# Causal attention: late keys of the diagonal blocks masked after the exponential by VectorE, in place of before it by PE

## What was changed

The mask matmul after each diagonal score block is left out, so late keys get an exponential of their raw score. After the last exponential of a diagonal block, VectorE takes the minimum of the block of four heads (128 x 4 x 128) with `open_keys`, which is 0 at late keys and 1e30 elsewhere, in place; the value matmul of that block waits for it. The minimum is a new step, "z", put into the order two steps behind the block's last S, or right before its W. The masks of the scores for the maxima stay on PE.

```diff
+def zeroed_behind(order):
+    scores = [at for at, what in enumerate(order) if what == "S"]
+    weighs = [at for at, what in enumerate(order) if what == "W"]
+    out = list(order)
+    for n, (j, half) in reversed(list(enumerate(VALUE_UNITS))):
+        if half == j // TB:
+            last = max(u for u, unit in enumerate(SCORE_UNITS) if unit[0:2] == (j, half))
+            out.insert(min(scores[last] + 3, weighs[n]), "z")
+    return "".join(out)
+ZEROED = [zeroed_behind(order) for order in ORDERS]
...
                             mm = pe.matmul(slot[:, y * w:y * w + w], k6[:, head, j * P:j * P + P], q6[:, head, hi - w:hi],
-                                           start=True, stop=not diag)
-                            if diag:
-                                mm = pe.matmul(slot[:, y * w:y * w + P], ident_b[:], mask_b[:, 1, :], start=False, stop=True)
+                                           start=True, stop=True)
...
                     def weigh(n):
...
+                        if half == j // TB:
+                            pe.wait_ge(a.zeroed, Q * ST + j + 1)
...
-                    walk(ORDERS[x], steps)
+                    steps["z"] = lambda j: zero_late(Q, x, j)
+                    walk(ZEROED[x], steps)
+
+                def zero_late(Q, x, j):
+                    dve.wait_ge(a.act_rd, Q * RDQ + READS[x][LAST_SCORE[VALUE_UNITS.index((j, j // TB))]])
+                    block = probs[:, j % 2, :, j * P:j * P + P]
+                    dve.tensor_tensor(block, block, open_keys[:].unsqueeze(1).broadcast_to([P, QH, P]), ALU.min).then_inc(a.zeroed, 1)
...
+                dve.tensor_scalar(open_keys[:], mask_f[:, 1, :], 1e30, None, ALU.add).then_inc(c.open, 1)
```

More of the change, by code:

```diff
@@ L152, in attention_stage @@
         mask_f = sb("mask_f", [P, 2, P])
-        mask_b = sb("mask_b", [P, 2, P], BF16)
+        mask_b = sb("mask_b", [P, P], BF16)
+        open_keys = sb("open_keys", [P, P])
         cos_sin = sb("cos_sin", [P, 2, S])
@@ L187, in attention_stage @@
         scratch = nc.dram_tensor("split_parts", (2, 3, GH, HD, S), BF16, kind="Internal").ap()
-        c = semaphores(nc, ctx, "ac", "ident rope mask cast ones ones_in vones")
+        c = semaphores(nc, ctx, "ac", "ident rope mask cast open ones ones_in vones")
         norm = semaphores(nc, ctx, "an", "x0 x1 x2 x3 stats aggr lnv rstd xn tr ev")
         a = semaphores(nc, ctx, "aa", "w0 w1 proj took swap sin rot hi rest mid lo kept0 kept1 rep00 rep01 rep10 rep11 vproj vt vtr vdone "
-                       "act_rd scores max max_rd m_ready m_in m_chain m_split va pv out")
+                       "act_rd scores max max_rd m_ready m_in m_chain m_split va pv zeroed out")
         units = ((1, 0), (0, 0), (1, 1), (0, 1))
@@ L346, in unit @@
                             if diag:
-                                mm = pe.matmul(bank[:, y * w + w - P:y * w + w], ident_b[:], mask_b[:, 0, :],
+                                mm = pe.matmul(bank[:, y * w + w - P:y * w + w], ident_b[:], mask_b[:],
                                                start=False, stop=True)
@@ L375, in scores @@
                             head = r * GH + x * QH + h + y
-                            diag = half == j // TB
                             mm = pe.matmul(slot[:, y * w:y * w + w], k6[:, head, j * P:j * P + P], q6[:, head, hi - w:hi],
-                                           start=True, stop=not diag)
-                            if diag:
-                                mm = pe.matmul(slot[:, y * w:y * w + P], ident_b[:], mask_b[:, 1, :], start=False, stop=True)
+                                           start=True, stop=True)
                         mm.then_inc(a.scores, 1)
@@ L642, in _ @@
                 dve.wait_ge(c.mask, 16)
-                dve.tensor_copy(mask_b[:], mask_f[:]).then_inc(c.cast, 1)
+                dve.tensor_copy(mask_b[:], mask_f[:, 0, :]).then_inc(c.cast, 1)
+                dve.tensor_scalar(open_keys[:], mask_f[:, 1, :], 1e30, None, ALU.add).then_inc(c.open, 1)
+                dve.wait_ge(c.open, 1)
                 for n in range(NMAX - 1):
```

## The program it belongs to

```python
q = rotary((x @ wq).reshape(b, s, 32, 16)); k = rotary(...); v = (x @ wv).reshape(...)
scores = einsum('bqhd,bkhd->bhqk', q, k) / sqrt(16)
scores = where(tril(ones(s, s)), scores, finfo.min)      # late keys are masked
out = einsum('bhqk,bkhd->bqhd', softmax(scores), v).reshape(b, s, 512)
# then out @ wo, a layernorm, a clustered dense layer, a selective scan, a mixture of LoRA experts
```

## The kernel as it stood

| what | before |
|---|---|
| time, median of 3 runs (range) | 2214.82 us (2214.18 to 2215.74) |
| the profiled execution's own time / its span | 2214.17 us / 2212.4 us |
| busy in the whole span: PE, VectorE (DVE), ScalarE (ACT), GpSimd (POOL) | 1910.1, 1679.8, 1238.7, 987.7 us |
| 140 to 740 us (attention): busy PE | 578.87 us |
| 140 to 740 us: busy VectorE | 416.78 us |
| 140 to 740 us: busy ScalarE | 359.07 us |

### Profiler output for the unedited kernel

How to read it: one execution, slowest core, us unless ns; L and a number is a source line. 1 busy time by engine, 2 the same in 40 slices (tenths; PEclk the granted TensorE clock), 3 DMA queues, 4 the chain that set the end, 5 groups by cost and what they waited for, 6 DMA issues and landing times. The chain is left out here.

```text
span 2212.4 us, 28912 instructions
## 1 busy us (share of the span) xinstructions
PE 1910.1 (86%) x7500; PEld 816.6 (37%) x7500; DVE 1679.8 (76%) x2483; ACT 1238.7 (56%) x2576; POOL 987.7 (45%) x775
## 2 busy tenths in 40 slices
PE   5899999899999749947888878888888889888995
PEld 2344444344444225523333323333333333333442
DVE  5677678567767136675999989998999989999442
ACT  2266566555665623236676665665776656556453
POOL 1000000000000001121899989997999887777321
PEclk9799999999999969968999999998999999999998
DMA  7254253352350163012300040004100241110400
GB/s 187 50 85 92 40 92 76 58 92 48 65 93 12 32 178 87 1 57 103 150 29 29 19 183 23 28 28 184 61 27 21 82 181 34 47 39 29 128 25 19
DMA packets 105514, 155.72 MB, mean 70 GB/s; under 512 B 15182, under 2 KB 69198, under 8 KB 101151
## 3 DMA queue, kind: packets, MB, share of 16 engines
q1 hardware_dynamic: 105375, 154.08, 26.1%
HBM read 119.47 MB, written 34.08 MB: 69 GB/s over the span
## 5 line engine op out<-in xcount | busy, mean ns | idle before, releaser
L1824 POOL TENSOR_TENSOR hc<-hs,work 128x512 f32<-128x512 f32 x512 | 671.8, 1330 | 137.4 <-DVE hs L2014 124.9
L1448 PE MATMUL ps<-hc,identity 128*128 128x512 f32 x1024 | 542.7, 633 | 93.5 <-POOL hc L1824 86.9
L1716 ACT ACTIVATE ps<-dts,na 128x512 f32<-128x512 f32 x512 | 346.2, 683 | 182.2 <-DVE hs L2014 180.2
L490 ACT ACTIVATE probs<-ps 128x512 f32<-128x512 f32 (+1 forms) x608 | 315.9, 578 | 230.1 <-PE ps L380 136.0
L1448 PEld LDWEIGHTS ps<-hc,identity 128*128 128x128 f32 x1024 | 185.3, 196 | 415.3 <-POOL hc L1824 257.5
L2014 DVE TENSOR_TENSOR_SCAN hs<-ps,state,dbx 128x512 f32<-128x512 f32 x256 | 318.0, 1269 | 15.7 <-ACT ps L1716 13.2
L2014 DVE TENSOR_TENSOR_SCAN hs<-ps,dbx 128x512 f32<-128x512 f32 x256 | 304.0, 1208 | 15.7 <-ACT ps L1716 7.3
L657 POOL TENSOR_TENSOR t_sin<-q_swap,cos_sin 128x512 f32<-128x512 f32 x32 | 41.6, 1300 | 601.5 <-DVE q_swap L552 601.5
L589 DVE TENSOR_REDUCE mx<-ps 128x1 f32<-128x512 f32 (+3 forms) x432 | 271.1, 665 | 32.7 <-PE ps L344 17.2
L1988 DVE TENSOR_TENSOR dbx<-ps,work 128x1024 f32<-128x1024 f32 x192 | 230.5, 1200 | 12.0 <-ACT ps L1607 12.0
L344 PE MATMUL ps<-k,q 96*128 96x512 bf16 (+3 forms) x768 | 228.5, 337 | 9.0 <-DVE mx L589 5.5
(11 more groups left out here) (200 smaller groups left out, 2484.3 us busy)
## 6 DMA issues: line engine op xcount, KB each, us to landing
work<-bc_d SPq DMA_DIRECT2D x32, 1024.0 KB, 12.7
split_parts<-parts SPq DMA_DIRECT2D x32, 384.0 KB, 5.0
k<-split_parts SPq DMA_DIRECT2D x96, 128.0 KB, 4.4
q<-split_parts SPq DMA_DIRECT2D x96, 128.0 KB, 4.4
wxr<-in_w_in SPq DMA_DIRECT2D x32, 256.0 KB, 2.8
wzr<-in_w_in SPq DMA_DIRECT2D x32, 256.0 KB, 2.6
y_d<-yo SPq DMA_DIRECT2D x32, 256.0 KB, 2.1
w<-in_w_qkv SPq DMA_DIRECT2D x8, 768.0 KB, 4.6
```

Source lines behind the costliest of these rows:

```text
L490: act.activation(probs[:, j % 2, h:h + heads, hi - w:hi], st_ps[u % SLOTS][:, 0:heads * w].rearrange("p (x n) -> p x n", x=heads), ACT.Exp ...
L1448: pe.matmul(ps[:, PY, :], keep.ident[:], hc[:, n % HC_RING, :], start=False, stop=(n == NS - 1)).then_inc(s.ys, 1)
L1716: act.activation(ps[:, PDA + DA_SLOT[n], :], dts[:, par, :], ACT.Exp, scale=col(na, m, n)).then_inc(s.da, 1)
L1824: pool.tensor_tensor(hc[:, n % HC_RING, :], hs[:, n % RING, :], bcb[:, NS + n, :], ALU.mult).then_inc(s.hc, 1)
```

## Timing with the edit

Change in run time: +3.3%.

The kernel takes 2288.88 us (2284.53 to 2292.54, 4 runs), against 2214.5 us for the kernel before beside it: a ratio of 1.0334, 95% interval 1.0319 to 1.0350. That is slower by 74 us, where 2238 us was predicted with a range up to 2268 us.

What follows compares the result with a forecast made beforehand. The prediction took PE in the attention, working in fixed order, to be held up by VectorE's reads of maxima. Its terms, +27, +11, +5 and -20 us, gave +23 us: 2238 us, 80% range 2200 to 2268 us.

Steps and rivals of the forecast that it cites:

- The tail: At each turn's end, the last minimum stands between last exponential and closing value matmul: 0.7 us in 16 turns, +11 us.
- VectorE standing still: In the attention, VectorE waits for an exponential with maxima queued behind it: +5 us by estimate.
- The time of the minima: On VectorE among the maxima, five of eight minima per turn, 55 us; half fills short gaps, so +27 us.
- the rival that VectorE's load is the loss: Theory B of the follow-up runs: VectorE is full, its 87 us of minima are themselves the loss; no chance given.
- PE's gain: In the attention, 512 mask matmuls removed from PE, at most 31 us; about two thirds come back, -20 us.

## Afterwards

### Why the direction was right and the size three times too small

The main cause is that PE's value matmuls at the end of each turn (its tail, from the closing of the maxima to the next turn's first maximum) wait for VectorE's minima. With the masks off PE and the minima done on VectorE after the exponentials (on a spare tile, so that late keys stayed unmasked), but with no value matmul waiting for one, the kernel took 2242.4 us; with only the last four diagonal blocks' value matmuls waiting it took 2289.4 us, 47 us more, which is the time of the full change (2288.9 us).

- **The tail was the step that failed.** The prediction put one minimum on the path at a turn's end, the one between the last exponential and the closing value matmul, 0.7 us in each of 16 turns, 11 us. That one term was nearly right: with this wait alone the kernel rose by 14.6 us, 0.91 us a turn. But the other minima behind the turn's last maximum (three by the order of steps; the prediction counted two) got no cost there, because VectorE idles, and the waits for them cost another 32.4 us, on average 0.68 us each (32.4 / 48). VectorE was free, but not in time: PE takes its work in a fixed order, so a value matmul held for its minimum also holds the scores behind it, these hold the next exponential, and that one the next minimum. In one tail the holds are 1.61, 0.80 and 1.00 us, and this tail is 9.78 us long, against 7.25 us before the change and 6.46 us with the minima in it and no value matmul waiting.
- The Trainium skill, "TensorE: Matmul & The Clock Gate", section "Architectural detail: the array is 16× 32×32, not 1× 128×128", says that PE's queue can pull weight loads ahead of matmuls in flight, and that ScalarE and VectorE are strictly first in, first out. The traces agree: the scores behind a value matmul that was held until 277.78 us began at 278.78 us, and a maximum behind a held minimum began 0.61 us after it (312.99 and 312.38 us).
- **PE's clock was not in the sum.** The share of its full clock that PE was granted fell from a mean of 0.992 to 0.967 over 140 to 740 us, which by estimate (0.025 of 600 us) is some 15 of the 74 us. The fall came with the waits: it was 0.982 where only the last value matmul of a turn waited and 0.963 where the last four did, so that by the same estimate (0.019 of 600 us) some 11 of the 32.4 us are the clock's.
- **VectorE standing still was sized too small.** It was estimated at 5 us. Making the minima wait for the exponentials, with nothing else changed, cost 19.7 us. In one kind of turn a minimum waits 1.64 us with maxima queued behind it, because the exponential stands behind a ScalarE copy that itself waits for VectorE's rotation step.
- **The time of the minima was about right.** The forecast was that VectorE's short gaps would hide half of the minima that fall among maxima, five of eight in each turn, 55 us, leaving 27 us. By the order of steps these are four, 44 us. The minima without any wait cost 22.0 us, of 87 us of busy time: the half, which had been taken without a working, held, and the count was one too high. The duration of one was right as well (683 ns forecast, 686 ns measured). So the rival that VectorE's load is the loss fails.
- **PE's gain was sized too high.** 20 us of the 31 us were expected back; leaving the masks out and adding nothing gave 12.4 us. In that run PE's waits for maxima grew from 79.4 and 26.6 us to 93.5 and 30.4 us (140 to 740 us), so much of what was saved turned into waiting.
- The sum: forecast +27, +11, +5 and -20, that is +23 us; measured +22.0, +47.0, +19.7 and -12.4, that is +76 us. Two thirds of the miss (36 of 53 us) is the tail.

That it is the place and not the number of the minima is also seen in a kernel that masks everything, with minima for the first four key blocks and PE's masks for the last four: 2239.9 us, so the four blocks of the tail alone are worth 49 us.

### What to carry to other kernels

An engine's idle time is no measure of the room for a step that another engine must wait for: ask whether the engine is free at the moment when the data are ready, and what stands in the waiting engine's queue behind the wait. A mask of 60 ns that PE puts into its own stream needs no hand-over; moved to another engine it puts a round trip between exponential and value matmul at every block, and at the end of a turn, where little other work is queued, the waits cost 47 us here, of which the last one of each turn was 14.6 us. The bare work, the wait before it and the wait behind it can be added one at a time on a spare tile, so that each is priced on top of the ones before.

### What the runs showed of the hardware that was not expected

PE's granted clock fell with the change, and that is part of the loss. In these windows of the kernel before, each row gives the first and last us, the length, and the busy us (with instructions) of PE, weight loads, VectorE, ScalarE and GpSimd; the three last figures are the mean granted clock, the DMA share and GB/s:

```profile
140.00:240.00 100.00, 98.26 (x675) 43.75 (x674) 70.09 (x125) 61.76 (x118) 5.07 (x4) 1.00 0.39 69
240.00:340.00 100.00, 98.53 (x663) 43.28 (x660) 73.86 (x132) 58.09 (x111) 5.08 (x4) 1.00 0.33 63
```

and in the changed kernel:

```profile
140.00:240.00 100.00, 87.53 (x528) 34.68 (x532) 72.72 (x129) 52.73 (x101) 5.41 (x4) 0.96 0.38 67
240.00:340.00 100.00, 89.59 (x527) 35.81 (x520) 71.00 (x126) 54.07 (x103) 5.42 (x4) 0.95 0.38 68
```

With PE busy for 88 to 90 us of 100 in place of 98, parts of these windows ran at 1.2 GHz and not at 2.4 GHz. What this costs is seen within the changed kernel, where two turns ran at the full clock. Four spans, each from one turn's closing of the maxima to the next turn's, the two kinds in turn:

```profile
525.54:566.83 41.29, 37.51 (x245) 14.81 (x245) 28.85 (x52) 22.11 (x43) 0.00 (x0) 1.00 0.21 34
566.83:618.02 51.19, 44.78 (x268) 18.03 (x261) 41.98 (x76) 29.20 (x56) 5.42 (x4) 1.00 0.49 99
618.02:660.77 42.75, 38.96 (x245) 15.42 (x245) 28.85 (x51) 22.10 (x43) 0.00 (x0) 0.96 0.16 26
660.77:713.35 52.58, 46.37 (x269) 18.25 (x261) 42.08 (x76) 29.22 (x56) 5.40 (x4) 0.97 0.45 82
```

At 0.96 and 0.97 the same work took 1.46 and 1.39 us longer. In the first and the third span PE goes through the same steps with the same holds at the turn's end until the clock falls in the third, to 1.2 GHz (granted 0.50 from 624.8 to 628.1 us); there the same matmuls take longer:

```profile
532.21 1.03 PE L404 MATMUL ps<-probs,va 128*32 128x256 f32 x16 [1.19 <-DVE probs L635]
533.40 1.88 PE L325 MATMUL ps<-xnT,w 128*128 x4
...
624.70 1.51 PE L404 MATMUL ps<-probs,va 128*32 128x256 f32 x16 [1.19 <-DVE probs L635]
626.53 2.69 PE L325 MATMUL ps<-xnT,w 128*128 128x512 f32 x4
```

Of 15 such spans 13 were below 1.00, and 2 before the change: at 1.4 us for each of 11 more, some 15 us of the 74 us by estimate. The larger part of the loss is not the clock's: one turn's tail, from 275 to 285 us, was 9.78 us long against 7.25 us before the change, and lost these 2.5 us in a stretch whose granted clock was the full one:

```profile
274.00:286.00 12.00, 8.59 (x79) 3.69 (x76) 6.05 (x13) 7.38 (x15) 0.00 (x0) 1.00 0.21 73
```

No run held the clock fixed, so how the loss divides between the waits themselves and the slower clock behind them stays an estimate.
